# Two biases and W2's parts of a routed block fetched ready, W1 split in its own order

## The diff under test

Four things change in the routed blocks.

- The biases: `b1` and `b2` of all experts are no longer loaded at the start and picked by a register. For each block two small transfers (128 x 4 and 128 x 1 values) bring the block's own into fixed columns, and ScalarE reads no expert number any more.
- W2: beside blocks 4 to 7 of the first shared expert, at chunk 2, ScalarE and VectorE split W2 of two experts each into a high and a low part, and SyncE stores the parts in DRAM. A routed block loads both parts, ready, in one transfer of 512 KB in place of W2's 256 KB, one step later than its W1 and rows, behind the wait for the block two before. The two operations that split W2 in every block are gone.
- W1: VectorE writes the parts in the order in which W1 lies, without the reordering of columns; TensorE now reads its 128 weight columns 4 elements apart.
- SyncE goes through the W2 loads and stores, and then turns to the fills of the expert regions and to routed block 0. Some semaphores are merged.

The diff (of unchanged lines only the nearest; merged semaphores cut):

```diff
@@ -91,6 +91,7 @@
...
                        for par in range(2)] for n in ("q", "k")]
+    w2_kept = nc.dram_tensor("w2_parts", (E, P, 2 * F), F32, kind="Internal").ap()
     zero_dram = nc.dram_tensor("zeros", (P - R * HK, SEQ), F32, kind="Internal").ap()
@@ -126,7 +127,7 @@
...
         wg = sb("wg", [P, E]); wg_hi = sb("wg_hi", [P, E], F32R); wg_lo = sb("wg_lo", [P, E], F32R)
-        b1_col = sb("b1_col", [P, E * FC]); b2_col = sb("b2_col", [P, E])
+        b1_now = sb("b1_now", [P, 2, FC]); b2_now = sb("b2_now", [P, 2])
         bs1_col = sb("bs1_col", [P, FC]); bs2_col = sb("bs2_col", [P, 1])
@@ -154,10 +155,13 @@
...
         w1_raw = sb("w1_raw", [P, 2, F]); w2_raw = sb("w2_raw", [P, 2, F])
-        w1_hi = sb("w1_hi", [P, 2, FC, P], F32R); w1_lo = sb("w1_lo", [P, 2, FC, P], F32R)
-        w2_hi = sb("w2_hi", [P, 2, FC, P], F32R); w2_lo = sb("w2_lo", [P, 2, FC, P], F32R)
+        w1_hi = sb("w1_hi", [P, 2, P, FC], F32R); w1_lo = sb("w1_lo", [P, 2, P, FC], F32R)
+        w2_parts = sb("w2_parts", [P, 2, 2, FC, P], F32R)
         x_rows_sb = sb("x_rows", [P, 2, SUB, W], F32R)
         ws1_raw = w1_raw[:, 1]; ws2_raw = w2_raw[:, 1]
+        w2_whole = (w1_raw[:, 0], w2_raw[:, 0])
         ws1_hi = sb("ws1_hi", [P, FC, P], F32R); ws1_lo = sb("ws1_lo", [P, FC, P], F32R)
...
@@ -210,16 +214,17 @@
...
                 if kind == "expert":
-                    s |= sems(f"{kind}{f}", "result w1_hi w1_lo w2_hi w2_lo x_ps x_hi x_lo")
-                    s["loaded"] = sem2(f"loaded_{kind}{f}")
+                    s |= sems(f"{kind}{f}", "result w1_hi w1_lo x_ps x_hi x_lo b1_in")
+                    s["loaded"] = sem2(f"loaded_{kind}{f}"); s["w2_in"] = sem2(f"w2_in_{kind}{f}")
                     s["stored"] = sem2(f"stored_{kind}{f}")
                 group.append(s)
-        at = sems("att", "init biased stats mv var rstd xn nmax_parts s_ps s_read st_ps probs pv_ps ctx_raw rden "
+        at = sems("att", "biased stats mv var rstd xn nmax_parts s_ps s_read st_ps probs pv_ps ctx_raw rden "
                          "nmaxT_ps nmaxT turn_ps turned ctxT_ps ctxT o_ps added v_ps v xT_ps xT q_ps q k_ps k "
...
         nmax_in = sem2("nmax_in")
-        qk_out = sem("qk_out"); stack_const = sem("stack_const"); stack_zero = sem("stack_zero")
+        w2_high = sem("w2_high"); w2_low = sem("w2_low")
+        qk_out = sem("qk_out"); stack_const = sem("stack_const")
         stack_in = sem2("stack_in")
@@ -231,6 +236,10 @@
...
         H_BANK, O_BANK, T_BANK, Y_BANK = 0, 4, 6, 7
+        def w2_split_at(k):
+            return (2 * k - E, 2 * k - E + 1) if E <= 2 * k < 2 * E else ()
@@ -308,7 +317,7 @@
...
             def turn_x(k, par, half):
-                pe.wait_ge(s["loaded"][par], 48 * (half + 1))
+                pe.wait_ge(s["loaded"][par], 32 * (half + 1))
                 wait(pe, s["x_lo"], k)
@@ -316,7 +325,7 @@
...
                 if routed:
-                    wh, wl, xh, xl = w1_hi[:, par, c, :], w1_lo[:, par, c, :], xb_hi[:, par, :], xb_lo[:, par, :]
+                    wh, wl, xh, xl = w1_hi[:, par, :, c], w1_lo[:, par, :, c], xb_hi[:, par, :], xb_lo[:, par, :]
                     if c == 0:
@@ -330,11 +339,11 @@
...
-            def output(k, par, c):
+            def output(k, par, half, c):
                 if routed:
-                    wh, wl = w2_hi[:, par, c, :], w2_lo[:, par, c, :]
+                    wh, wl = w2_parts[:, par, 0, c, :], w2_parts[:, par, 1, c, :]
                     if c == 0:
-                        pe.wait_ge(s["w2_lo"], k + 1)
+                        pe.wait_ge(s["w2_in"][par], 32 * (half + 1))
                 else:
@@ -359,7 +368,7 @@
...
                     if exists(k - 1 - lo, count - lo):
-                        output(k - 1, 1 - par, c)
+                        output(k - 1, 1 - par, half - 1 + par, c)
                     if c == 1 and routed and exists(k + 1, count):
@@ -379,6 +388,12 @@
...
                     act_turned(act, rt[0], k + AHEAD, 0, bank[:, T_BANK, :])
+                if place == 2:
+                    for e in w2_split_at(k):
+                        act.wait_ge(const_in, 16 * (LOADS + e + 1))
+                        act.wait_ge(pads_in, 32 + 16 * (e - 1)) if e > 1 else None
+                        act.activation(w2_parts[:, e % 2, 0, :, :].rearrange("p c d -> p (c d)"), w2_whole[e % 2], ACT.Copy)\
+                           .then_inc(w2_high, 1)
@@ -400,17 +415,15 @@
...
         def act_blocks(act, s, f, count, routed, beside=None, lo=0):
-            def expert(k):
-                at_k = slice(k, k + 1) if isinstance(k, int) else bass.ds(k, 1)
-                return act.value_load(blk_e[0:1, at_k], min_val=0, max_val=E - 1)
             def x_hi(k, par):
...
-            def relu(k, c, e):
-                bias = bs1_col[:, c:c + 1] if e is None else b1_col[:, bass.ds(e * FC + c, 1)]
+            def relu(k, par, c):
+                bias = b1_now[:, par, c:c + 1] if routed else bs1_col[:, c:c + 1]
+                if routed and c == 0:
+                    act.wait_ge(s["b1_in"], 16 * (k + 1))
                 act.wait_ge(s["h_ps"], FC * k + c + 1)
@@ -421,8 +434,7 @@
...
             def y(k, par):
-                e = expert(k) if routed else None
-                bias = bs2_col[:, 0:1] if e is None else b2_col[:, bass.ds(e, 1)]
+                bias = b2_now[:, par:par + 1] if routed else bs2_col[:, 0:1]
                 act.wait_ge(s["h_used"], FC * (k + 1))
@@ -430,11 +442,10 @@
...
                 if exists(k - lo, count - lo):
-                    e = expert(k) if routed else None
                     for c in range(FC):
...
                             beside(k, c)
-                        relu(k, c, e)
+                        relu(k, par, c)
                         if c == 1 and routed and exists(k + 1, count):
@@ -623,8 +634,14 @@
...
                     dve_gates(dve, s)
-            dve.wait_ge(x_first, 16)
+                if place == 2:
+                    for e in w2_split_at(k):
+                        dve.wait_ge(w2_high, e + 1)
+                        dve.tensor_tensor(w2_parts[:, e % 2, 1, :, :].rearrange("p c d -> p (c d)"), w2_whole[e % 2],
+                                          w2_parts[:, e % 2, 0, :, :].rearrange("p c d -> p (c d)").bitcast(F32),
+                                          ALU.subtract).then_inc(w2_low, 1)
+            dve.wait_ge(x_first, 32)
             stats(0)
@@ -676,9 +693,9 @@
...
             def w1(k, par, half):
-                dve.wait_ge(s["loaded"][par], 48 * (half + 1))
+                dve.wait_ge(s["loaded"][par], 32 * (half + 1))
                 wait(dve, s["h_ps"], FC * (k - 1))
-                dve.tensor_copy(w1_hi[:, par, :, :], w1_raw[:, par, :].rearrange("d (p c) -> d c p", c=FC))\
+                dve.tensor_copy(w1_hi[:, par, :, :].rearrange("d p c -> d (p c)"), w1_raw[:, par, :])\
                    .then_inc(s["w1_hi"], 1)
@@ -699,14 +716,9 @@
...
                 dve.wait_ge(s["w1_hi"], k + 1)
-                dve.tensor_tensor(w1_lo[:, par, :, :], w1_raw[:, par, :].rearrange("d (p c) -> d c p", c=FC),
-                                  w1_hi[:, par, :, :].bitcast(F32), ALU.subtract).then_inc(s["w1_lo"], 1)
-            def w2(k, par, half):
-                dve.wait_ge(s["loaded"][par], 48 * (half + 1))
-                wait(dve, s["h_used"], FC * (k - 1))
-                dve.tensor_copy(w2_hi[:, par, :, :].rearrange("p c d -> p (c d)"), w2_raw[:, par, :])\
-                   .then_inc(s["w2_hi"], 1)
+                dve.tensor_tensor(w1_lo[:, par, :, :].rearrange("d p c -> d (p c)"), w1_raw[:, par, :],
+                                  w1_hi[:, par, :, :].rearrange("d p c -> d (p c)").bitcast(F32), ALU.subtract)\
+                   .then_inc(s["w1_lo"], 1)
@@ -737,8 +749,6 @@
...
                 if exists(k - lo, count - lo):
-                    if routed:
-                        w2(k, par, half)
                     for c in range(FC):
@@ -793,12 +803,6 @@
...
         def pool_blocks(pool, s, count):
-            def w2(k, par):
-                pool.wait_ge(s["w2_hi"], k + 1)
-                pool.tensor_tensor(w2_lo[:, par, :, :].rearrange("p c d -> p (c d)"), w2_raw[:, par, :],
-                                   w2_hi[:, par, :, :].rearrange("p c d -> p (c d)").bitcast(F32), ALU.subtract)\
-                    .then_inc(s["w2_lo"], 1)
             def send(k, par, half):
@@ -808,8 +812,6 @@
...
             def body(k, par, half):
-                if exists(k, count):
-                    w2(k, par)
                 if exists(k - 3, count):
@@ -821,7 +823,6 @@
...
                 wait(sp, s["w1_lo"], k - 1)
-                wait(sp, s["w2_lo"], k - 1)
                 wait(sp, s["x_ps"], k - 1)
@@ -829,17 +830,41 @@
...
                   .then_inc(s["loaded"][par], 16)
-                sp.dma_start(w2_raw[:, par, :], W2[bass.ds(e, 1), :, :].rearrange("o (p c) d -> (o p) (c d)", c=FC))\
-                  .then_inc(s["loaded"][par], 16)
```

(67 more changed lines are left out.)

## The computation

```python
def _L0_ffn_ref(x, Wg, W1, b1, W2, b2, Ws1, bs1, Ws2, bs2):
    D_MODEL, D_FF, N_EXPERTS, TOP_K = (128, 512, 8, 2)
...
    logits = xf @ Wg
    top_vals, top_idx = jax.lax.top_k(logits, TOP_K)
    top_w = jax.nn.softmax(top_vals, axis=-1)
    combine = jnp.zeros((T, N_EXPERTS), x.dtype).at[jnp.arange(T)[:, None], top_idx].add(top_w)
    h = jax.nn.relu(jnp.einsum('td,edf->tef', xf, W1) + b1)
    sparse = jnp.einsum('te,tef,efd->td', combine, h, W2)
    sparse = sparse + combine @ b2
    shared = jax.nn.relu(xf @ Ws1 + bs1) @ Ws2 + bs2
    out = sparse + shared
    return out.reshape(B, S, D)
x = x + 0.5 * _L0_ffn_ref(_layernorm(x, axis=-1), ...)
x = x + _L0_attn_ref(_layernorm(x, axis=-1), ...)
x = x + 0.5 * _L0_ffn_ref(_layernorm(x, axis=-1), ...)
```

## Baseline

| | |
|---|---|
| median of 3 runs | 1086.92 us (1085.7 to 1088.05) |
| the profiled execution | 1084.42 us, its span 1082.6 us |
| TensorE matmul (PE) busy | 942.7 us (87%) |
| VectorE (DVE) busy | 854.5 us (79%) |
| ScalarE (ACT) busy | 696.5 us (64%) |
| GpSimd (POOL) busy | 459.8 us (42%) |
| bytes moved by DMA | 109.54 MB, mean 101 GB/s |
| from 130 to 270 us, inside the first routed stage (140.00 us) | PE busy 131.96, DVE 124.45, ACT 117.29, POOL 101.22; DMA share 0.50 |
| from 113.4 to 130 us, around its start (16.60 us) | PE busy 6.62, DVE 6.26; granted clock 0.59 |

### Its profile

The page is one execution under the profiler, slowest core; times in us unless marked ns, Lnnn a source line. Parts: engine busy times, 40 slices in busy tenths (PEclk is TensorE's granted clock), DMA queues, the critical chain, the costliest instruction groups (busy, mean ns, idle before and its releaser), DMA issues. The chain is left out here.

```text
span 1082.6 us, 19282 instructions
## 1 busy us (share of the span) xinstructions
PE 942.7 (87%) x4864; PEld 615.9 (57%) x4864; DVE 854.5 (79%) x2150; ACT 696.5 (64%) x1232; POOL 459.8 (42%) x457
## 2 busy tenths in 40 slices
PE   3798489999627999999998999999996789999995
PEld 2576377777403455455554545555543567777674
DVE  6787479999528878888887889898953589999868
ACT  0466378888410776667676576766673478888784
POOL 4777238888721102011413204130304528888830
PEclk9999789999855999999999899999997789999998
DMA  6113745455214213130414014131100434455335
GB/s 184 48 48 129 236 120 158 155 158 156 72 59 139 77 35 115 36 113 21 134 36 129 25 35 133 35 98 35 56 3 23 146 117 156 156 156 156 101 103 157
DMA packets 88998, 109.54 MB, mean 101 GB/s; under 512 B 14617, under 2 KB 52633, under 8 KB 88921
## 3 DMA queue, kind: packets, MB, share of 16 engines
q1 hardware_dynamic: 78936, 88.09, 27.1%
q0 software_dynamic: 9984, 20.60, 5.8%
HBM read 62.41 MB, written 41.45 MB: 96 GB/s over the span
## 5 line engine op out<-in xcount | busy, mean ns | idle before, releaser
L1110 DVE TENSOR_REDUCE sb_nmax<-banks 128x1 f32<-128x512 f32 x512 | 331.2, 680 | 40.1 <-PE banks L949 33.9
L1048 ACT ACTIVATE sb_probs<-banks 128x512 f32<-128x512 f32 x320 | 179.4, 604 | 122.4 <-PE banks L958 119.1
L958 PE MATMUL banks<-sb_xb,sb_xT 128*128 128x512 f32 x512 | 228.8, 452 | 1.3 <-ACT sb_probs L1048 0.8
L949 PE MATMUL banks<-sb_xT,sb_xb 128*128 128x512 f32 x512 | 212.5, 423 | 18.9 <-DVE sb_nmax L1110 11.4
L807 POOL DMA_INDIRECT expert_rows<-sb_y_rows,sb_result_i x184 | 196.2, 1066 | 50.5 <-issue 49.7
L718 DVE TENSOR_TENSOR sb_h_lo<-banks,sb_h_hi 128x512 fp32r<-128x512 f32 x248 | 165.4, 685 | 42.3 <-ACT sb_h_hi L421 41.9
L958 PEld LDWEIGHTS banks<-sb_xb,sb_xT 128*128 128x128 f32 x512 | 96.1, 189 | 127.4 <-ACT sb_probs L1048 74.1
L421 ACT ACTIVATE sb_h_hi<-banks 128x512 fp32r<-128x512 f32 x248 | 148.8, 600 | 13.6 <-PE banks L308 1.7
L415 ACT ACTIVATE banks<-banks,sb_b_col 128x512 f32<-128x512 f32 x184 | 122.3, 665 | 26.9 <-PE banks L308 16.0
L949 PEld LDWEIGHTS banks<-sb_xT,sb_xb 128*128 128x128 f32 x512 | 99.4, 195 | 56.3 <-DVE sb_nmax L1110 36.6
L784 POOL DMA_INDIRECT sorted_rows<-sb_y_rows,sb_row_i x64 | 62.4, 976 | 94.1 <-DVE sb_row_i L553 76.9
(11 more groups left out here) (178 smaller groups left out, 1721.4 us busy)
## 6 DMA issues: line engine op xcount, KB each, us to landing
sb_w_raw<-in_L_ffn_W_dram SPq DMA_DIRECT2D x92, 256.0 KB
sb_x_rows<-sorted_rows SPq DMA_DIRECT2D x46, 260.0 KB
sb_picked<-expert_rows SPq DMA_DIRECT2D x16, 512.0 KB, 4.4
sb_xb<-q_stacks SPq DMA_DIRECT2D x32, 192.0 KB
sb_xT<-k_stacks SPq DMA_DIRECT2D x128, 48.0 KB
sorted_rows<-sb_no_tokens SPq DMA_DIRECT2D x16, 260.0 KB, 2.7
sb_xT<-sb_probs SPq DMA_DIRECT2D x4, 1024.0 KB, 10.4
q_stacks<-sb_qk_hi SPq DMA_DIRECT2D x14, 256.0 KB
```

Of the source, the lines that this page charges most:

```text
L949: pe.matmul(bank[:, S_BANK + third(par, j), :], q_st[:, g, qt * P:(qt + 1) * P], k_st[:, g, r, :], start=True, stop=True).then_inc(at["s_p ...
L958: pe.matmul(bank[:, ST_BANK + third(par, s), :], k_st[:, g, r, kt * P:(kt + 1) * P], q_st[:, g, :], start=True, stop=True).then_inc(at["st ...
L1048: act.activation(ring(s), bank[:, ST_BANK + third(par, s), :], ACT.Exp).then_inc(at["probs"], 1)
L1110: dve.tensor_reduce(nmax[:, g % 2, r:r + 1, qt], bank[:, S_BANK + third(par, j):S_BANK + third(par, j) + 1, :], AX.X, ALU.max, negate=True ...
```

## A guess before measuring

TensorE was taken to set the pace in the routed stages. 1086.9 - 15.5 (routed blocks) + 7.5 (start of the first routed stage) gave about 1079 us, 8 in 10 within 1067 to 1094 us.

## Timing with the edit

Run time went up by 1.7%.

The kernel became slower: 1104.74 us median of 4 runs (1103.83 to 1105.74) against 1086.56 us of the kernel before beside it, a ratio of 1.0166 with a 95% interval of 1.0148 to 1.0184. The spans of the two profiled executions, 1102.8 and 1082.6 us, are 20.2 us apart.

A forecast was written before the change was run, and what follows sets the result against it.

The forecast's parts named there:

- 15.5 us gained in the routed blocks: Routed stages: 14.5 us from 0.33 us a block over 44 blocks, and about 1 us from turning the rows.
- 7.5 us lost at the start of the first routed stage: Start of the first routed stage: block 0 out 6 us later, and 1.5 us for W2 of block 1.
- Block 0 goes out 6 us later: First routed stage: fills stand behind the last W2 store, run to 120 us, land at 122.5 us, delaying block 0 6 us.
- its last store was put at 111 us: Shared block 7, behind chunk 2: the last W2 store estimated at 111 us, from ScalarE at 104.81 us plus halting for W2.
- The last term of the start: First routed stage: W2 of block 1, now behind 4 MB of zeros for the attention's stacks, costs 1.5 us.
- The wait for W1's low part vanishes, 0.33 us a block: Where a routed block begins: VectorE gains some 0.85 us, so TensorE's 0.33 us wait vanishes, 14.5 us over 44 blocks.
- the waits for banks, rows and biases add little: Routed blocks: the bank, rows and bias waits were taken to add little; no size given.
- The 1 us more: Routed blocks: about 1 us more gained, as turning the rows no longer waits for W2.
- the way to a slower kernel: Routed blocks: late 512 KB W2 parts or W1 columns 4 apart add 0.3 us a block, about 1100 us; slower 0.22.

## Review

### Why the forecast was wrong

The forecast was 1079 us: 15.5 us gained in the routed blocks, 7.5 us lost at the start of the first routed stage. Measured was 1104.7 us.

**The main cause** of the slower kernel is the splitting of W2 beside the shared blocks. With that work alone left out, W2 copied in DRAM instead and the routed blocks loading as many bytes as in the kernel after, the kernel took 1087.35 us, 1.0011 times the kernel before, against 1.0166 with it: 17.4 us less. By the traces, 15.6 us of this are the start of the first routed stage, where block 0's rows are issued at 129.95 us with the work and at 114.40 us without it; in the kernel before it is 117.13 us.

**The second cause** is the routed blocks themselves. Between the spans of the kernels before and after lie 20.2 us: 12.8 us at that start, 9.1 us in the two routed stages, and 1.8 us gained elsewhere. Leaving out the W2 work did not mend the blocks, whose two stages stayed 7.9 us longer than before; the kernel came level because its block 0 went out 2.7 us earlier than in the kernel before and 3 us were gained outside the routed stages. For the forecast it is the larger miss: the routed blocks are 23 us of the 28 us between the forecast and the spans, the start 7 us, and 2 us went the other way elsewhere.

**"Block 0 goes out 6 us later": right in direction, less than half of what it was.** It was 12.8 us. The step that was mis-sized is the pace of the W2 work: its last store was put at 111 us and issued at 115.75 us. Of each pair of experts the second W2 is fetched only after ScalarE has split the first, and ScalarE and VectorE stand still in their queues for it: ScalarE waited 2.75, 2.93, 2.99 and 3.00 us, in shared blocks 4 to 7. These waits halt the shared blocks too: TensorE then stood idle for 4.2 us beside block 6, where the kernel before has 0.9 us, and for 2.3 us beside block 7. Its last matmul of the shared blocks began at 120.6 us, against 111.2 us without the W2 work. The granted clock was 0.66 of full speed from 100 to 110 us, around the longer of these pauses, where the kernel before had 1.00; so part of the stretch ran at the lower level, 1.2 GHz. Behind the last store the fills of the regions took 8.9 us to issue, where they had lain under shared blocks before. Putting the fills in the middle of the W2 loop did not help: block 0's rows came at 130.25 us, as the W2 loads then waited for the fills. SyncE went through both one after the other. The last term of the start, 1.5 us for the W2 of block 1 behind the zeros, was not isolated; TensorE shows no wait for that W2, and the rows of block 2 went out 15.0 us after those of block 0, against 12.4 us before.

**"The wait for W1's low part vanishes, 0.33 us a block": right, and outweighed.** VectorE's copy of W1 fell from 1268 to 427 ns and its subtraction from 1060 to 683 ns, and in the steady run of the blocks TensorE no longer waited for W1. By the mean distances between the starts of TensorE's matmuls (13 blocks of each routed stage, 175 to 265 and 915 to 1005 us) that freed 0.35 us a block. But the period, the time from one block to the next, rose from 6.76 to 6.92 us in place of falling by 0.33 us. The step that failed was the next one, that the waits for banks, rows and biases add little: the forecast took one wait away and did not work out when the next ones would end. By the same distances the slower weight loads took 0.24 us a block back and the later rows 0.2 us; the other matmuls stood 0.234 us apart in place of 0.230 us, 0.07 us a block. The 1 us more that was forecast for transposes that no longer wait for W2 did not come either, as they now waited for the rows. Late W2 parts and columns 4 apart had been named as the way to a slower kernel, with 0.3 us a block and about 1100 us; the blocks became 0.16 us slower, and that the time came near is the doing of the start. The cost of the biases to SyncE had not been named.

- *SyncE became the pace of the rows.* Ahead of a block's W1 and rows SyncE now issues the W2 parts of the block two before it, which wait until ScalarE has finished the block two before that one, then two bias transfers. The rows went out 4.5 to 4.8 us behind the W2 parts, and in every other block TensorE's transposes had to wait for them, up to 0.9 us beyond the usual distance. With the rows issued ahead of parts and biases, all else equal, no wait for rows was left and the period was 6.65 us; with the biases alone as before, 6.69 us. The kernel with the old biases has the same 512 KB of W2 parts and the same wait ahead of the rows, so these alone do not make them late: the two bias transfers on top do. They cost 2.0 us of SyncE's time (rows 4.5 us behind the parts with them, 2.5 us without) for 2.5 KB of data.
- *TensorE's weight loads slowed.* Weight columns 4 float32 elements apart took 309 to 320 ns to load, against 189 ns side by side. Elsewhere the matmuls stayed 0.23 us apart; behind the transposes the next matmul came 0.43 us later instead of 0.31 us. Two groups of transposes a block make it 0.24 us, over 44 blocks some 10 us. Reading the columns side by side, with nothing else changed, moved the time by 2 to 3 us only by the medians, as the waits for rows grew (from 2.3 to 6.0 us between 160 and 290 us). With rows issued first as well the period fell from 6.65 to 6.54 us, 0.11 us a block: the distances shrank by the 0.24 us, and a wait for the biases took about half of it back.

The Trainium skill states in "SBUF — State Buffer", section "Door 1: The DMA port swizzle (why `[64,N]` ≈ `[32,N]`)", that this memory has 16-byte cachelines and that an access which crosses to a new line pays a penalty. Four float32 elements are 16 bytes, so here each column is on a new line; the trace agrees, with 309 to 320 ns against 189 ns for TensorE, and 1268 ns against 427 ns for VectorE's copy of the same size. No run tried another distance, so that the lines are the whole reason is not shown. The change moved the strided read from VectorE, which did it in two operations a block, to TensorE, which has the tighter schedule.

**The remainder.** With side-by-side columns, rows first and the fills moved, the kernel took 1088.8 us and its period was 6.54 us, 0.1 us above the 6.43 us that the forecast's 0.33 us would have left of 6.76 us. There TensorE waited for the activations of blocks whose biases had come late (2.5 us in five waits between 890 and 1010 us). Two things stay open. The runs of the kernel with rows first spread from 1093.63 to 1101.81 us: the fastest, whose period was read, gained the 11 us that the period promised, the median one 8.3 us. And the kernel with the fills moved was 4.7 us faster by the medians with nothing gained at the place that was edited. Both are smaller than the 17 us of the main cause.

### What to carry to other kernels

Work that is moved "beside" another stage is free only if no queue in that stage must wait for it: ask for each of its waits which engine stands still and what stands behind it in the same queue. Here four transfers of 256 KB that were asked for only when they were needed, and the transfers of the next stage queued behind them, cost 12.8 us; the best routed blocks of any of these kernels (6.54 us against 6.76 us) would have given back some 10 us. And where a stage's bound is one engine with a wait of 0.3 us, look at what issues that stage's transfers before you add to it: the issue lasted 0.33 us for 2 KB as for 256 KB, and with what SyncE did ahead of it a bias transfer of 2 KB stood 1.3 us behind the transfer before.

### What the runs showed that was not expected

- A bias transfer of 128 x 4 values stood 1.3 us behind the one before it in SyncE's stream, and the load behind it 2.0 us, though each issue itself lasts 0.33 us. Between them SyncE reads the expert's number and passes its waits; how the time divides was not measured.
- Weight columns 4 float32 elements apart load in 309 to 320 ns, side by side in 189 ns, and the difference shows behind a group of transposes (0.43 against 0.31 us to the next matmul), hardly elsewhere (0.234 against 0.230 us).
- VectorE's subtraction gains less from contiguous columns (1060 to 683 ns) than its copy (1268 to 427 ns).
- Without b1 and b2 of all experts loaded at the start and without the W2 work, block 0's rows were issued 2.7 us earlier than in the kernel before. TensorE's eighth group of token transposes was then already 3.0 us ahead (82.14 against 85.19 us); why was not tried.
